# Behind the last attention slot: first products in a bank of their own, unit activations one step later; mask built later, vectors in one load

## What was changed

Behind the last slot (tiles 28 to 31) the first products of the feed-forward go into bank 5 and stand in front of the logits, counts, transposes of m and second products of the step; the turning of the next tile no longer waits for their Gelu. The shared expert's down products all use bank 4. ScalarE and VectorE do a unit's activation and product one step after its gates. On GpSimd, clearing the mask and copying the small identity move behind the first five input roots. Nine vectors, the router's bias and the two gates are laid out as one array and loaded with one DMA, the four columns of the first bias with one more; before it was 16 DMAs.

```diff
-        t_ps, xt_ps, h_ps = ps[:, 7, 0:P], ps[:, 7, P:2 * P], ps[:, 7]
-        GATE, UP, DOWN, XT = (0, 1), (2, 3), (4, 5), (7, 6)
+        t_ps, xt_ps = ps[:, 7, 0:P], ps[:, 7, P:2 * P]
+        GATE, UP, XT = (0, 1), (2, 3), (7, 6)
+        down_bank = lambda v: 4 if v < NG else (5, 4)[v % 2]
+        first_bank = lambda c: 7 if CA_SLOT[c] + 5 <= NS else 5
...
-            for dst, src in net.const_loads():
-                sp.dma_start(dst, src).then_inc(const_in, 16)
+            sp.dma_start(net.vectors[:], a["vectors"].rearrange("(o d) -> o d", o=1).to_broadcast([P, len(VECTORS) * D + EXP + 2])).then_inc(const_in, 16)
+            sp.dma_start(net.fc1_bias[:], a["fc1_b"]).then_inc(const_in, 16)
...
# TensorE
                 c = at_stage(t - 1, 5)
-                if c is not None:
+                if c is not None and first_bank(c) == 7:
                     pe.wait_ge(h_done, c + 1)
...
                 pe.wait_ge(xT_lo_done, c + 1)
+                if first_bank(c) == 5:
+                    pe.wait_ge(o_lo_done, NS)
+                    pe.wait_ge(h_done, c)
                 for n in range(4):
-                    ins = mm3(nc, h_ps[:, n * P:(n + 1) * P], net.fc1_hi[:, n, :], net.fc1_lo[:, n, :], xT_hi[:, c % 2], xT_lo[:, c % 2])
+                    ins = mm3(nc, ps[:, first_bank(c), n * P:(n + 1) * P], net.fc1_hi[:, n, :], net.fc1_lo[:, n, :], xT_hi[:, c % 2], xT_lo[:, c % 2])
...
             def down_start(v):
                 if v == 0:
                     pe.wait_ge(o_lo_done, NS)
-                if v > 1:
-                    pe.wait_ge(down_out, v - 1)
+                if v > 0:
+                    pe.wait_ge(down_out, v if v < NG else v - 1)
...
                 if slot(t + 1):
                     projection_k(t + 1)
                     projection_v(t + 1)
+                c = at_stage(t, 5)
+                if c is not None and first_bank(c) == 5:
+                    first(c)
...
                     second(c)
                 c = at_stage(t, 5)
-                if c is not None:
+                if c is not None and first_bank(c) == 7:
                     first(c)
...
# ScalarE and VectorE
-                for u in UNITS.get(t, ()):
+                for u in UNITS.get(t - 1, ()):
...
# GpSimd
-            nc.gpsimd.memset(mask[:], 0.0).then_inc(zeroed, 1)
-            pool.wait_ge(ident_ready, 1)
-            pool.wait_ge(zeroed, 2)
-            for half in range(2):
-                rows = slice(64 * half, 64 * half + 64)
-                nc.gpsimd.tensor_copy(ident16[rows], ident[rows, rows]).then_inc(ident16_ready, 1)
-                pool.wait_ge(ident16_ready, half + 1)
             def mask_rows():
+                pool.wait_ge(in_root, 5)
+                nc.gpsimd.memset(mask[:], 0.0).then_inc(zeroed, 1)
+                pool.wait_ge(ident_ready, 1)
+                pool.wait_ge(zeroed, 2)
+                for half in range(2):
+                    rows = slice(64 * half, 64 * half + 64)
+                    nc.gpsimd.tensor_copy(ident16[rows], ident[rows, rows]).then_inc(ident16_ready, 1)
+                    pool.wait_ge(ident16_ready, half + 1)
                 pool.wait_ge(mask_in, 32)
-                pool.wait_ge(in_root, 5)
```

More of the change, by code:

```diff
@@ L60 @@
 MATRICES = ("wq", "wk", "wv", "wo")
+VECTORS = ("ln1_g", "ln1_b", "ln2_g", "ln2_b", "ln3_g", "ln3_b", "sa_bo", "ca_bo", "fc2_b")
 def network(nc, net, a, out):
@@ L496, in shared_down_product @@
                     for half in range(2):
-                        ins = nc.tensor.matmul(ps[:, DOWN[v % 2], t * P:(t + 1) * P], hid[:, shared_unit(g, half) % 4, t * P:(t + 1) * P],
+                        ins = nc.tensor.matmul(ps[:, down_bank(v), t * P:(t + 1) * P], hid[:, shared_unit(g, half) % 4, t * P:(t + 1) * P],
                                                net.wd[:, SHARED, half, :], start=(t == 0 and half == 0), stop=(half == 1), skip_group_check=True)
@@ L520, in block_down_product @@
                     for half in range(2):
-                        ins = nc.tensor.matmul(ps[:, DOWN[v % 2], s * P:(s + 1) * P], hid[:, u % 4, half * BLK + s * P:half * BLK + (s + 1) * P],
+                        ins = nc.tensor.matmul(ps[:, down_bank(v), s * P:(s + 1) * P], hid[:, u % 4, half * BLK + s * P:half * BLK + (s + 1) * P],
                                                net.wd[:, bass.ds(e, 1), half, :].rearrange("p o n -> p (o n)"),
@@ L635, in gelu @@
                 for n in range(4):
-                    ins = nc.scalar.activation(h[:, c % 2, n, :], h_ps[:, n * P:(n + 1) * P], ACT.Gelu, bias=net.fc1_bias[:, n:n + 1],
+                    ins = nc.scalar.activation(h[:, c % 2, n, :], ps[:, first_bank(c), n * P:(n + 1) * P], ACT.Gelu, bias=net.fc1_bias[:, n:n + 1],
                                                scale=1.0 / WSCALE)
@@ L671, in block_out @@
                 for s in range(2):
-                    ins = nc.scalar.activation(ys[:, b % YS, s, :], ps[:, DOWN[v % 2], s * P:(s + 1) * P], ACT.Copy,
+                    ins = nc.scalar.activation(ys[:, b % YS, s, :], ps[:, down_bank(v), s * P:(s + 1) * P], ACT.Copy,
                                                scale=xs[:, b % XS, s, P + 1:P + 2])
@@ L680, in _ @@
                 if t == 4:
-                    act.wait_ge(const_in, 16 * net.n_const)
+                    act.wait_ge(const_in, 32)
                     nc.scalar.activation(net.gates[:], net.gates_raw[:], ACT.Tanh).then_inc(tanh_done, 1)
@@ L939, in shared_out @@
                 dve.wait_ge(down_full, v + 1)
-                nc.vector.scalar_tensor_tensor(out=r[:, tiles(g)], in0=ps[:, DOWN[v % 2], :].rearrange("p (t n) -> p t n", t=TG),
+                nc.vector.scalar_tensor_tensor(out=r[:, tiles(g)], in0=ps[:, down_bank(v), :].rearrange("p (t n) -> p t n", t=TG),
                                                scalar=net.ffn_gate[:, 0:1], in1=r[:, tiles(g)], op0=ALU.mult, op1=ALU.add).then_inc(down_out, 1)
@@ L1176, in _ @@
                 if t == 0:
-                    pool.wait_ge(const_in, 16 * net.n_const)
+                    pool.wait_ge(const_in, 32)
                 if slot(t - 3):
@@ L1220, in program @@
         net.half_neg = sb("half_neg", [P, TG])
-        net.gates_raw, net.gates, net.ffn_gate = sb("gates_raw", [P, 2]), sb("gates", [P, 2]), sb("ffn_gate", [P, 1])
-        net.wide = {n: sb(f"wide_{n}", [P, D]) for n in ("ln1_g", "ln1_b", "ln2_g", "ln2_b", "ln3_g", "ln3_b", "sa_bo", "ca_bo", "fc2_b")}
+        net.vectors = sb("vectors", [P, len(VECTORS) * D + EXP + 2])
+        net.wide = {name: net.vectors[:, n * D:n * D + D] for n, name in enumerate(VECTORS)}
+        net.router_bias = net.vectors[:, len(VECTORS) * D:len(VECTORS) * D + EXP]
+        net.gates_raw = net.vectors[:, len(VECTORS) * D + EXP:len(VECTORS) * D + EXP + 2]
+        net.gates, net.ffn_gate = sb("gates", [P, 2]), sb("ffn_gate", [P, 1])
         net.gate_gain, net.gate_bias = sb("gate_gain", [P, D]), sb("gate_bias", [P, D])
-        net.router_bias = sb("router_bias", [P, EXP])
         net.fc1_bias = sb("fc1_bias", [P, FF // P])
@@ L1231, in program @@
         net.router_raw, net.router_hi, net.router_lo = sb("router_raw", [P, EXP]), sb("router_hi", [P, EXP], F16), sb("router_lo", [P, EXP], F16)
[L1233 to L1243, removed]
-        network(nc, net, a, out)
[L1247 to L1251, removed]
+        network(nc, net, a, out)
+_NAMES = {"x": "x", "mask": "mask_BxS2_bk0"}
+_NAMES |= {n: f"L0_xattn_{n}" for n in ("sa_wq", "sa_wk", "sa_wv", "sa_wo", "ca_wq", "ca_wk", "ca_wv", "ca_wo")}
 def lay_out(inputs):
@@ L1263, in lay_out @@
     ctxT = np.asarray(inputs["ctx_1024"]).reshape(TOK, D).T
-    return {"ctxT": ctxT, "late": late, "wd": wd, "fc2": fc2, "router": np.asarray(inputs["L0_ffn_Wr"]).T}
+    vectors = [np.asarray(inputs[f"L0_xattn_{n}"]) for n in VECTORS] + [np.asarray(inputs[n]) for n in ("L0_ffn_rb", "g_xattn", "g_ffn")]
+    fc1_b = np.asarray(inputs["L0_xattn_fc1_b"]).reshape(FF // P, P).T
+    return {"vectors": np.concatenate([v.reshape(-1) for v in vectors]), "fc1_b": fc1_b, "ctxT": ctxT, "late": late, "wd": wd, "fc2": fc2, "router": np.asarray(inputs["L0_ffn_Wr"]).T}
 def kernel(**inputs):
```

## What the kernel has to compute

```python
x = x + tanh(g_xattn) * xattn(layernorm(x), ctx, weights, mask)
#   xattn: x = ln1(x + attention(x, x)); x = ln2(x + attention(x, ctx)); x = ln3(x + gelu(x @ fc1 + b1) @ fc2 + b2)
m = layernorm(x)
shared = (silu(m @ Wg_s.T) * (m @ Wu_s.T)) @ Wd_s.T
scores, idx = top_k(sigmoid(m @ Wr.T + rb), 2)
x = x + tanh(g_ffn) * (shared + sum over the two experts e: score_e * expert_e(m))
```

## Baseline

| what | us |
| --- | --- |
| time, median of 3 runs (872.37 to 874.79) | 874.52 |
| the profiled execution's own time | 872.26 |
| its span | 870.5 |
| TensorE busy, share of the span | 776.4, 89% |
| TensorE busy in 40 to 650 us (610 us, granted clock 1.00) | 591.0 |
| TensorE busy in 670 to 690 us (20 us, granted clock 0.73) | 12.4 |
| TensorE busy in 690 to 710 us (20 us, granted clock 0.91) | 13.8 |
| TensorE busy in 710 to 730 us (20 us, granted clock 1.00) | 18.6 |
| gates of unit 10 to the end of the last down product before the table | 718.6 to 732.1 |
| table done | 736.6 |

### Its profile

The page is one execution under the profiler, slowest core; times in us unless marked ns, Lnnn a source line. Parts: engine busy times, 40 slices in busy tenths (PEclk is TensorE's granted clock), DMA queues, the critical chain, the costliest instruction groups (busy, mean ns, idle before and its releaser), DMA issues.

```text
span 870.5 us, 37255 instructions
## 1 busy us (share of the span) xinstructions
PE 776.4 (89%) x15938; PEld 680.1 (78%) x15938; DVE 626.7 (72%) x1478; ACT 601.9 (69%) x1000; POOL 540.7 (62%) x958
## 2 busy tenths in 40 slices
PE   4889999999999999999999999999985776999950
PEld 3778888888888888899889898898874544899950
DVE  3767778788888977988897887778776555344424
ACT  3667777888888788878888887887884331466630
POOL 2446466666655687678758766766676463377770
PEclk9999999999999999999999999999999798899995
DMA  7594486611100000000000000000000011334328
GB/s 204 215 290 103 102 205 155 164 50 34 31 25 18 13 18 12 7 13 25 6 9 19 18 7 12 18 13 7 12 19 16 19 50 32 86 106 111 108 68 292
DMA packets 75924, 59.05 MB, mean 68 GB/s; under 512 B 6161, under 2 KB 68497, under 8 KB 75505
## 3 DMA queue, kind: packets, MB, share of 16 engines
q1 hardware_dynamic: 71216, 47.21, 19.9%
q0 software_dynamic: 4544, 9.45, 3.2%
HBM read 24.62 MB, written 29.92 MB: 63 GB/s over the span
## 4 chain that ended last, share of the span: by engine, by line
PE 62%; DVE 14%; ACT 13%; issue 5%; POOL 3%; DMA 2%; SPq 0%; POOLq 0%; DVEq 0%
PE ps L33 11%; PE ps L34 10%; PE ps L35 10%; PE ps L405 6%; PE ps L382 5%; PE ps L393 5%; PE ps L416 4%; POOL y_rows L1167 3%; PE ps L420 3%; PE ps L521 3%; PE ps L442 3%; DVE a_o_lo L787 2%; ACT f_h L636 2%; ACT L636 2%; ACT a_prob L617 2%
## 5 line engine op out<-in xcount | busy, mean ns | idle before, releaser
L1086 POOL TENSOR_TENSOR a_prob<-a_prob,a_rtotal 128x512 f32<-128x512 f32 x128 | 134.2, 1069 | 86.2 <-DVE a_rtotal L783 85.7
L787 DVE TENSOR_TENSOR a_o_lo<-ps,a_o_hi 128x1024 f16<-128x1024 f32 x64 | 78.1, 1220 | 51.1 <-ACT a_o_hi L626 51.0
L607 ACT ACTIVATE a_qT<-ps 128x1024 f32<-128x1024 f32 x64 | 65.9, 1029 | 61.4 <-PE ps L35 61.2
L617 ACT ACTIVATE a_prob<-a_prob 128x512 f32<-128x512 f32 x128 | 75.7, 623 | 39.8 <-DVE a_prob L773 39.8
L1167 POOL DMA_INDIRECT y_rows<-a_pT,a_early x78 | 74.7, 957 | 42.6 <-issue 22.3
L773 DVE TENSOR_TENSOR a_prob<-ps,a_top 128x512 f32<-128x512 f32 x128 | 82.5, 686 | 2.2
L382 PEld LDWEIGHTS ps<-a_kT,a_qT 64*64 64x64 f32 x4096 | 73.7, 135 | 12.3 <-issue 8.1
L770 DVE TENSOR_REDUCE a_top<-ps 128x16 f32<-128x1024 f32 x64 | 77.7, 1214 | 7.1 <-PE ps L382 7.1
L382 PE MATMUL ps<-a_kT,a_qT 64*64 64x64 f32 x4096 | 74.1, 219 | 7.0 <-issue 7.0
L1161 POOL DMA_INDIRECT rows<-f_pay,f_at_i x64 | 64.9, 1015 | 21.3 <-issue 15.8
L626 ACT ACTIVATE a_o_hi<-ps 128x1024 f16<-128x1024 f32 x64 | 65.7, 1026 | 17.1 <-PE ps L405 16.7
(11 more groups left out here) (220 smaller groups left out, 2812.2 us busy)
## 6 DMA issues: line engine op xcount, KB each, us to landing
rows<-a_early SPq DMA_DIRECT2D x16, 1056.0 KB, 10.3
a_early<-rows SPq DMA_DIRECT2D x39, 132.0 KB, 2.9
a_early<-in_late SPq DMA_DIRECT2D x10, 256.0 KB, 6.0
c_all<-in_ctxT SPq DMA_DIRECT2D x1, 2048.0 KB, 12.7
x_gated<-in_x SPq DMA_DIRECT2D x4, 512.0 KB, 7.7
f_pay<-f_pay SPq DMA_DIRECT2D x32, 64.0 KB, 1.8
x_all<-y_rows SPq DMA_DIRECT2D x8, 256.0 KB, 5.4
c_all<-y_rows SPq DMA_DIRECT2D x8, 256.0 KB, 5.9
```

The costliest lines, as they stand in the source:

```text
L617: nc.scalar.activation(prob[:, n % 2, r], prob[:, n % 2, r], ACT.Exp, scale=SCALE).then_inc(exp_done, 1)
L787: nc.vector.tensor_tensor(o_lo[:].rearrange("p c b s -> p b c s"), pair[2].rearrange("p b (c s) -> p b c s", c=8), o_hi[:].rearrange("p c ...
L1086: nc.gpsimd.tensor_tensor(p, p, rtotal[:, r].unsqueeze(2).to_broadcast([P, 8, S]), ALU.mult).then_inc(prob_done, 1)
```

## Timing with the edit

Change in run time: -0.69%.

The kernel with the change took 868.09 us (median of six runs, 865.07 to 870.38), the kernel before 874.65 us (median of six, 872.37 to 875.64). The ratio is 0.9931, with a 95% interval of 0.9908 to 0.9955: faster by 6.6 us, clear of noise, in the forecast range, and less than the forecast 9.5 us.

What follows compares the result with a forecast made beforehand. The prediction took a loop of waits, not work, to bound the kernel behind the last slot. Three shorter steps gave about 9 us, the start nothing; its sum was 874.5 minus 9.5, 865.0 us, range 858.5 to 871.5.

Steps and rivals of the forecast that it cites:

- A loop of waits bounds the steps behind the last slot: Behind the last slot, waits rather than work take the time; steps of 9 to 10 us become 6 to 7.
- Three steps give about 9 us: Behind the last slot, three shortened steps together save about 9 us; some of 16.3 us of waits overlap.
- The change cuts both waits, the turning's through the own bank: TensorE's 6.7 us for the Gelu to free bank 7 goes by bank 5; ScalarE's 9.6 us for gates by later tanh.
- Units near TensorE's limit: From unit 4 on, behind the last slot, TensorE is nearer to its limit; no size given.
- one new wait of 1 to 2 us: One new wait of 1 to 2 us arises at the unit behind the double one.
- one down bank cheap: One bank for the shared down products costs little, since the next two units' gates lie between them.
- The start gives nothing: At the start, about 1 us more on GpSimd is hidden and fewer vector loads free no waiting engine: nothing counted.
- The slow clock at the last units: Idle TensorE brings slow clock to last units, doubling their 13.5 us: about 883 us; slower by over 0.3%, chance 0.06.

Runs made afterwards that it cites:

- the part behind the last slot alone: Kernel before with first products in bank 5 and in front, one down bank, later unit activations; mask and vector loads unchanged: 869.52 us, ratio 0.9936.

## Afterwards

### Why the prediction was right, and where it was too high

**The main cause.** The change makes the kernel faster because ScalarE and VectorE do a shared unit's activation one step after its gates. Before, the tanh stood in ScalarE's program ahead of the next tile's Gelu and waited for the unit's gates, and with it waited Gelu, turning, first products and the gates of the next step. With nothing but this later activation the kernel took 865.9 us against 874.2 us (ratio 0.9892, interval 0.9857 to 0.9928). ScalarE's 9.6 us of waits for gates ahead of the tanh vanish from the trace, and between the last attention slot and the block table TensorE is idle for 19.6 us in place of 24.3 us. That stretch is 9.0 us shorter in all; the other 4.2 us are the same matrix work at a granted clock of 0.95 in place of 0.89, and since unchanged instructions ran there at 0.93 in another execution, it is open how much of this the change brings. ScalarE's activation and VectorE's product were moved by one edit, so their shares are not separated; the wait of the tanh was ScalarE's.

**A loop of waits bounds the steps behind the last slot: right in kind.** The Gelu passes of the last four tiles came 27.0 us from first to last before and 20.6 us after, on average 9.0 and 6.9 us a step, where the forecast had 9 to 10 and 6 to 7. That the averages fit is in part luck: the single steps were 10.3, 8.9 and 7.8 us before and 8.3, 4.5 and 7.9 us after, and unchanged instructions took 24.4 us for the three in another execution, at a granted clock of 0.86 in place of 0.75. The Trainium skill's page Perfetto Trace Analysis says in its section Optimization Strategy to look, within one regime, for an engine's gaps and for the semaphore that blocks it. The traces agree, with one thing added: the tanh that the Gelu had to wait for has no data in common with it, it only stood ahead of it in the engine's order.

**Three steps give about 9 us: mis-sized.** They gave 6.4 us (27.0 less 20.6), and of that 5.5 us were left at the block table. With the clock's part in it, the pairs of executions give from 3.8 us (24.4 less 20.6) to 7.8 us (27.0 less 19.2, the latter with the part behind the last slot alone). Two table loads of 1.28 us each stay in the first of the three steps. The last step gave nothing: it took 7.8 us before, and 7.9 us after, where VectorE does the product of the earlier unit ahead of the low half of the x and TensorE waits 2.0 us for that half; in another execution of the same instructions it took 6.8 us, at a granted clock of 0.88 in place of 0.78. The forecast read its 9 to 10 us from the first two steps, took the third to be as long, and let all of the difference through; the old wait was replaced, in part, by other waits. Its sum then takes off 9.5 us where the steps were said to give about 9; no run shows the other half microsecond.

**The change cuts both waits, the turning's through the own bank: half right, and the step that failed.** Both waits vanish, 6.7 us of the turning among them, but they were two views of one blockage. Once the activations come later, the Gelu runs while the gates do, and the turning waits for it for only 1.7 us in all, with the bank still shared. The own bank and front place without the later activations gave 871.8 us (ratio 0.9965, interval 0.9939 to 0.9992); put on top of them, with the one down bank, they gave 869.5 us where the later activations alone gave 865.9. The forecast priced the front place at nothing. The traces show the waits that come with it: with first products in front, TensorE waited 4.7 us for the low halves of the x and 2.0 us (behind the small products 0.8 us) for the residual before turning, and ScalarE 16.3 us in place of 12.5 for the second products. With own bank and later activations in both, the kernel took 867.7 us with the front place and 863.0 without, with intervals that just touch. About 1.1 us of that lies in the stretch behind the last slot, no more than two executions of the same instructions differed by there, and 4.9 us of the profiled difference arose ahead of it, where both programs are alike. So the waits are shown, and their price is not.

**Units near TensorE's limit, one new wait of 1 to 2 us, one down bank cheap: right as far as shown.** After the change, the gates of unit 7 waited 1.7 us for the product of unit 5, a wait that the trace before does not have. No wait of a down product for its bank shows in the trace after.

**The start gives nothing: right.** With the mask built later and 2 DMAs in place of 16 alone, the kernel took 874.6 us against 874.2 us (ratio 1.0005, interval 0.9977 to 1.0033). The mask was ready at 16.7 us and first read at 20.15 us. The Trainium skill's Perfetto Trace Analysis, section DMA Optimizations, calls batching small transfers into larger ones the primary step where a kernel is bound by DMA and its use of the main memory is high. These runs show only a case where it gave nothing: in the first 60 us of the traces no engine waited for the vectors.

**The slow clock at the last units: did not come.** From 710 to 730 us the granted clock was 1.00 before and after. It moved elsewhere: from 670 to 690 us it was 0.73 before and 0.84 after, from 690 to 710 us 0.91 before and 0.85 after, in one execution of each.

### What to carry to other kernels

In these traces an instruction that waited at its place in ScalarE's program held back all behind it, related or not: in a pipeline of steps, put what depends on this step's long matrix work one step later on the engine that consumes it. Of two waits in one loop, removing the one may dissolve the other, so the gains must not be added up, and a second remedy may bring new waits of its own. Moving the work of the longest chain to the front of an engine's order also moves its wait there, in front of small work that other engines need. And where the same instructions differ by 2.6 us between two executions, two profiles cannot place a gain of 1 us.

### What was not expected of the hardware

- The same instructions took 79.1 us and 76.5 us in the stretch from the last slot to the table, in two executions, with the same 24.3 us of idle TensorE; the rest was the granted clock, 0.89 against 0.93. Another such pair had the same clock (0.90 and 0.89), and TensorE idle for 21.1 and 19.9 us.
- Two kernels whose instructions are the same up to the last slot came to its query copy at 629.65 and 634.55 us, 0.8% apart. TensorE's gaps that nothing in the profile explains ("issue", up to 2.9 us for one) came to 12.0 and 13.7 us and its busy time to 599.8 and 601.3 us up to there; what makes the gaps was not tried. Over all eight kernels profiled, that copy started between 629.65 and 636.39 us, a spread as wide as the gain of the change.
